# Reordering TensorE's stream in a two-layer cross-attention: score products and query halves

### What is the reference?

```python
# layer 0: x is (4, 1024, 512), ctx is (4, 64, 512)
attn = softmax(einsum('bsd,btd->bst', x, ctx))
ti = einsum('bst,btd->bsd', attn, ctx)
h = tanh(concat([x, ti]) @ trans_W + trans_b) + x
# layer 1
Q, K, V = heads(h @ Wq.T + bq), heads(ctx @ Wk.T + bk), heads(ctx @ Wv.T + bv)
attn = softmax(einsum('bhqd,bhkd->bhqk', Q, K) / sqrt(32))
r = h + (attn @ V) @ Wo.T + bo
out = (r - mean(r)) * rsqrt(var(r) + 1e-5) * gamma + beta
```

### What was edited?

On TensorE, the score products of tile 0 of the next block move from behind output tile 0 to right behind the attended product, with a wait that the first two attended chunks have left the banks; those of tile 1 move from behind output tile 2 to behind output tile 0. The queries, which took contraction quarters 0 and 1 and then 2 and 3 for chunks 0 and 1, and then chunk 2 and chunk 3 whole, now take quarters 0 and 1 for all four chunks first and then quarters 2 and 3 chunk by chunk, with the transposes of tile 3 between chunks 1 and 2. In the first step ScalarE copies transposed tile 0 ahead of the high half of h chunk 0. ScalarE's exponential of tile 0 and VectorE's shift of tile 0 move up with the score products.

```diff
             def attn_scores(st, d, t):
                 if t == 0:
+                    if d:
+                        pe.wait_ge(att_lo, st.at(0, 2 * PART))
                     pe.wait_ge(q_lo, st.at(d, PER_BLOCK))
...
                 queries(st, 1, (0, 1), (0, 1))
                 probs_T(st, 2)
-                queries(st, 1, (0, 1), (2, 3))
-                queries(st, 1, (2,), ks)
+                queries(st, 1, (2, 3), (0, 1))
+                queries(st, 1, (0,), (2, 3))
+                queries(st, 1, (1,), (2, 3))
                 probs_T(st, 3)
-                queries(st, 1, (3,), ks)
+                queries(st, 1, (2,), (2, 3))
+                queries(st, 1, (3,), (2, 3))
                 if st.last_but_one:
                     return
                 for c in range(CHUNKS):
                     attend(st, c)
+                attn_scores(st, 1, 0)
                 layer0_scores(st, 2)
                 output(st, 0, ks[:2])
                 layer0_scores_T(st, 2)
                 output(st, 0, ks[2:])
-                attn_scores(st, 1, 0)
+                attn_scores(st, 1, 1)
                 output(st, 1)
-                output(st, 2, ks[:2])
                 layer0_probs_T(st, 2)
-                output(st, 2, ks[2:])
-                attn_scores(st, 1, 1)
+                output(st, 2)
                 output(st, 3)
...
# ScalarE
                 tanh(st, 1, 0)
-                h_split(st, 1, 0)
+                if prev:
+                    h_split(st, 1, 0)
                 probs_T_hi(st, 0)
+                if not prev:
+                    h_split(st, 1, 0)
...
                 scores0(st, 2)
+                probs_exp(st, 1, 0)
                 probs0_exp(st, 2)
-                probs_exp(st, 1, 0)
                 probs0_T(st, 2)
...
# VectorE
                     attended_lo(st, c)
+                shifted(st, 1, 0)
                 turn(st, 1, 2)
                 turn(st, 1, 3)
                 probs0(st, 2)
                 residual_stats(st, 0)
-                shifted(st, 1, 0)
                 residual_stats(st, 1)
```

### What does the profiler show before the change?

One profiled execution on the slowest core, in us unless ns is written; L12 is line 12 of the kernel. 1 busy time (PEld: TensorE's weight loads), 2 busy tenths in 40 slices (PEclk: granted clock), 3 DMA queues, 4 the chain that ended last, 5 costly groups with the idle time before them and its releaser, 6 DMA issues.

```text
span 465.6 us, 7329 instructions
## 1 busy us (share of the span) xinstructions
PE 449.4 (97%) x2340; PEld 375.6 (81%) x2340; DVE 364.7 (78%) x527; ACT 240.1 (52%) x385; POOL 232.9 (50%) x236
## 2 busy tenths in 40 slices
PE   8999998999999999999999999999999999999991
PEld 7888787788887888788887888878887888888780
DVE  5884797769885897769886798668886798788977
ACT  6664636832478126841468135851469225755541
POOL 2031066321568337681558428681458517653586
PEclk9999999999999999999999999999999999999997
DMA  7999047531042540526033350526024350047013
GB/s 268 349 297 231 10 109 163 181 73 20 2 123 81 132 96 12 178 67 152 0 79 124 107 118 0 158 90 158 1 49 156 98 106 2 23 144 197 1 45 136
DMA packets 58268, 50.44 MB, mean 108 GB/s; under 512 B 23680, under 2 KB 40832, under 8 KB 58240
## 3 DMA queue, kind: packets, MB, share of 16 engines
q1 hardware_dynamic: 58240, 50.09, 38.5%
HBM read 28.58 MB, written 20.97 MB: 106 GB/s over the span
## 4 chain that ended last, share of the span: by engine, by line
PE 76%; DVE 7%; SPq 5%; issue 3%; ACT 3%; DMA 3%; POOL 1%; DVEq 0%; ACTq 0%; POOLq 0%
PE acc L408 26%; PE out_ps L408 25%; PE sc_ps L408 13%; PE pT_ps L529 4%; PE pT_ps L443 2%; SPq L310 2%; DMA r<-w 2%; DMA xf<-xT 1%; PE acc L485 1%; PE acc L486 1%; SPq L314 1%; ACT pT_s L780 1%; DVE pT_s L1053 1%; SPq L282 1%; DVE xf L1202 1%
## 5 line engine op out<-in xcount | busy, mean ns | idle before, releaser
L1319 POOL TENSOR_TENSOR s<-s,rden 128x1024 f32<-128x1024 f32 x28 | 58.1, 2076 | 127.9 <-DVE rden L1048 127.9
L408 PE MATMUL acc<-x_s,w_s 128*128 128x512 f32 x384 | 96.2, 398 | 0.0
L408 PE MATMUL out_ps<-wo_s,act_s 128*128 128x512 f32 x360 | 91.3, 399 | 0.5 <-DVE act_s L982 0.4
L408 PEld LDWEIGHTS acc<-x_s,w_s 128*128 128x128 f32 x384 | 70.4, 188 | 15.4
L408 PEld LDWEIGHTS out_ps<-wo_s,act_s 128*128 128x128 f32 x360 | 65.6, 188 | 14.5 <-issue 0.6
L774 ACT ACTIVATE s<-s 128x1024 f32<-128x1024 f32 x28 | 29.7, 1062 | 75.3 <-DVE s L1037 75.3
L408 PEld LDWEIGHTS sc_ps<-k_bd,q_s 128*128 128x128 f32 x360 | 46.8, 190 | 3.6 <-DVE q_s L982 1.0
L408 PE MATMUL out_ps<-act_s,wq_s 128*128 128x512 f32 x192 | 48.2, 400 | 0.3 <-DVE act_s L992 0.3
L408 PE MATMUL sc_ps<-k_bd,q_s 128*128 128x256 f32 x360 | 48.0, 283 | 0.5 <-DVE q_s L982 0.5
L408 PE MATMUL acc<-act_s,wq_s 128*128 128x512 f32 x192 | 47.9, 398 | 0.0
L1342 POOL TENSOR_TENSOR r<-r,bcast 128x512 f32<-128x512 f32 x28 | 36.5, 1304 | 20.8 <-ACT r L796 20.8
(11 more groups left out here) (166 smaller groups left out, 758.7 us busy)
## 6 DMA issues: line engine op xcount, KB each, us to landing
h_scr<-h_turn SPq DMA_DIRECT2D x32, 256.0 KB, 4.8
r<-h_scr SPq DMA_DIRECT2D x28, 256.0 KB, 2.8
out<-r SPq DMA_DIRECT2D x28, 256.0 KB, 2.0
xf<-xT SPq DMA_DIRECT2D x6, 1024.0 KB, 5.5
xf<-xT SPq DMA_DIRECT2D x8, 256.0 KB, 4.9
cw_b<-cw_scr SPq DMA_DIRECT2D x6, 256.0 KB, 3.9
hf<-w SPq DMA_DIRECT2D x4, 256.0 KB, 3.9
h_turn<-wkT SPq DMA_DIRECT2D x4, 256.0 KB, 5.7
```

The costliest lines, as they stand in the source:

```text
L408: mm = pe.matmul(out_ap, stat(a, k), mov(b, k), start=first and k == ks[0] and j == 0, stop=last and k == ks[-1] and j == 2)
L1319: pool.tensor_tensor(p, p, rden[:, t, :].unsqueeze(2).to_broadcast((P, HEADS, KEYS)), ALU.mult).then_inc(p_norm, PART)
```

### How fast was the old version?

| | before |
|---|---|
| time, median of 3 runs | 467.27 us |
| profiled execution, its own time | 467.71 us |
| its span in the profile | 465.6 us |
| PE busy (TensorE) | 449.4 us, 97% |
| DVE busy (VectorE) | 364.7 us, 78% |
| ACT busy (ScalarE) | 240.1 us, 52% |
| POOL busy (GpSimd) | 232.9 us, 50% |
| PE busy between 180 and 231 us | 50.92 of 51.00 us |
| PE busy between 386 and 466 us (end) | 68.05 of 80.00 us |
| granted TensorE clock, mean | 0.993 of full speed |

### Did it help?

New time over old: 1.0454, so slower.

With the change the kernel takes 488.51 us, the median of 6 runs (487.56 to 491.17), against 467.68 us before (6 runs beside them). The ratio is 1.0454, 95% interval 1.0426 to 1.0483: 20.8 us slower. The profiled execution took 491.17 us, its span is 489.0 us, at a mean granted clock of 0.974 (the other five had 0.980 to 0.984 at spans of 485.4 to 487.7).

The account below looks back on a forecast made before the run. TensorE was taken as the bound; stalls of 13.25 us in five middle steps, 0.3 in the first and 2.3 in the last made 15.8 us, so 483.0 us, between 479.0 and 486.0.

Parts of the forecast that it names:

- TensorE is the bound and has no idle time to fill in the middle steps: Blocks 1 to 5: TensorE is busy 50.92 of 51.00 us, so moving the score products brings nothing by itself.
- the main cause is the stall ahead of the attended product: In five middle steps the attended product starts late, at 253.2 instead of 250.55 in one: 2.65 us each, 13.25 us.
- What makes ScalarE late: Query chunk 2 ends at 249.3 instead of 246.6, so ScalarE's copy of tile 3 starts near 250.66 instead of 248.01.
- The size of one stall: Ahead of the attended product in a middle step, TensorE was to wait 2.65 us.
- The first step: Step 0 has no normalise: a stall of 1.95 us, minus 1.6 us of old waits given back, costs 0.3 us.
- The last step: Its stall was put at 2.3 us, as its attended product starts a little later already.
- The sum of the stalls: Over all steps: 13.25 us in five middle steps, 0.3 in the first and 2.3 in the last, together 15.8 us.
- together 15.8, so 483 us: Whole kernel: the steps' costs of 15.8 us were added to the time before, giving 483 us.
- The slack of the layer-0 probabilities behind the moved score products: With tile 0 shifted earlier on VectorE, the layer-0 probabilities were to keep about 0.7 us of slack.

### Why was the prediction too low: it had the stall, and not the slower clock behind it?

It was forecast at 483.0 us (479.0 to 486.0), slower; it took 488.51, 20.8 us over before. The main cause is a stall of TensorE ahead of the attended product in each of seven steps, some 15 us in all, made by the new order of the queries while ScalarE and VectorE kept their order; the other 5 us come from matmuls that were granted half the clock behind some of the stalls.

- That TensorE is the bound and has no idle time to fill in the middle steps: held. With the queries' old order put back and everything else of the change kept, the kernel took 467.27 us against 467.79 before, and by the trace that half microsecond comes from the first step, whose attended product starts 0.94 us earlier.
- That the main cause is the stall ahead of the attended product: held, and shown from two sides. ScalarE copies query chunk 2 and, from the second step on, normalises before it copies probability tile 3; in the new order that comes too late, and TensorE waits 16.9 us in seven steps. With the old query order the waits were 0.3 us. With the new query order and the copies on ScalarE and VectorE reordered to fit, the wait was gone and the time 466.25 us.
- What makes ScalarE late: forecast as the end of query chunk 2, now behind the transposes of tile 3. In the trace the nearer cause is query chunk 1, which ends right ahead of them (ScalarE starts to copy it at 255.65 and the transposes start at 255.39; before, the copies of chunks 0 and 1 were done by 244.78 and the transposes started at 246.82). Three bias copies of h follow it on ScalarE, 1.94 us, and the copy of chunk 2 starts right behind them at 258.08, when chunk 2 had ended at 257.84. The two paths end within some 0.2 us of each other, so the forecast size of the stall fits, but through a path that was not the last to end: that part is luck. No run moved the bias copies alone.
- The size of one stall, forecast at 2.65 us from the kernel before: the waits are 2.49 to 2.57 us, and a step without a clock fall adds 2.4. The first step was put at 0.3 and cost 0.60: its wait on the transposed tile shrank from 1.3 to 0.6 us and did not vanish. The last step, put at 2.3, waits 2.5. The sum of the stalls, forecast at 15.8, was about 15.0 in the profile.
- The step that failed is "together 15.8, so 483 us": it took TensorE's matmuls as fast behind the stall as ahead of it. They were not. So the sum had no term for a slower clock, and gave no reason for leaving it out. After five of the seven waits the granted clock fell to 0.50 of 2.4 GHz, that is 1.2 GHz, for some 3 us, and the first 12 matmuls of the attended product took 4.3 to 4.6 us instead of the 3.0 us behind the other two waits. Each fall cost 1.6 to 1.8 us, about 8.4 us in the profiled execution (491.17 us, the slowest of six) and about 5 in the median one, which took 488.51 us, against 483.40 with the stalls filled by matmuls.
- That the clock follows from the idle time is shown by filling the stall: with ten more matmuls in each stall the clock stayed at 1.00 and the kernel took 483.40 us, about what had been forecast for the stall alone. The Trainium skill, page "TensorE: Matmul & The Clock Gate", section "Part 1: The HAM clock gate (the "warmup" mystery)", has two levels for the array, with an idle array at the lower one, 1.2 GHz. The granted clock of 0.50 behind the stalls agrees with that level; in the waits themselves, all seven of them, it still stood at 1.00.
- The slack of the layer-0 probabilities behind the moved score products, estimated at 0.7 us, was enough: TensorE waits there in no step.

What stays open: which of the seven stalls is followed by a fall. After two waits of 2.49 us the clock stayed at 1.00, after two others of 2.49 us it fell, and so it did after one of 1.79 us. How many falls the executions without a profile had is not known; 5 us at some 1.7 us each would be three in the median one, an estimate.

### What carries over to other kernels?

When one engine's order is changed, walk the order of work of the engines that serve it: a result that now comes later holds up everything that stands behind its copy, here another copy whose data had been ready some 3 us earlier, and reordering the consumers took the whole loss back (488.51 to 466.25 us). Price a new stall on a saturated TensorE as its length plus the slower matmuls behind it: here 2.5 us of waiting added 2.4 us to a step alone and 4.0 to 4.2 with a clock fall. A tight place can be seen ahead of time where the producer of the last operand ends just before its reader starts: in the kernel before, VectorE's half of tile 3 ended at 250.35, 0.2 us before the attended product started at 250.55:

```profile
249.12 1.23 DVE L1053 TENSOR_TENSOR pT_s<-pT_ps,pT_s 128x1024 fp32r<-128x1024 f32 x1 [0.86 <-ACT pT_s L780]
```

### What did the runs show of the hardware?

Behind waits of 1.8 to 2.6 us TensorE's granted clock fell to half, though the engine had been busy throughout ahead of the wait (53.11 of 53.11 us between 206.13 and 259.24, in the changed kernel). The fall comes behind the wait, not in it: the clock is 1.00 in the 2.57 us of the wait, at 261.81 the engine starts again, the first microsecond is granted 0.92, the half clock holds from 262.80 on, and the full one is back by 266.25. It does not come each time: in the profiles, five of seven stalls of 1.8 to 2.6 us were followed by it in the changed kernel, and two of seven of 1.8 to 1.9 us with one normalise moved behind the copy. Executions of the changed kernel spread over 3.6 us (487.56 to 491.17), those with the stalls filled over 0.5 us (483.16 to 483.66), and the mean granted clock is lowest (0.974) in the longest.
